# Late x loads over ten turns, 32 channels of x summed on TensorE, VectorE's x sums two channels at a time in PSUM, and the weights' setup ahead of the last three conv turns

## The diff under test

The x loads of half 1's late channels go out in turns 0, 1, 3, 4, 5, 7, 8 and 9 instead of 0 to 7. TensorE sums channels 0 to 31 of half 1 instead of 0 to 23, the last eight after turn 1; its sum now lies in `bank_t`, and ScalarE copies it in turn 2 and no longer ahead of turn 0. VectorE adds the other 32 channels two at a time into a PSUM accumulator instead of four at a time into SBUF. Half 0's `sum_conv(0, 0)` and the others move behind, `centre_weights` and the first `scale_y` go ahead of the last convolution sums, and TensorE's setup matmuls go ahead of turns 28 to 30.

```diff
--- before.py
+++ after.py
@@ -47,10 +47,11 @@
 SQUARES = 4
 PIECES = C // SQUARES
 EARLY_SQUARES = 20
+X_TURNS = (0, 1, 3, 4, 5, 7, 8, 9)
 CHUNK = 8
 BOTH = 2 * SLOT
 
-ON_TENSOR = (C - LOAD, 24)
+ON_TENSOR = (C - LOAD, C // 2)
 QUAD = 4
 GROUP = 8
 GROUPS = C // GROUP
@@ -227,7 +228,8 @@
         bank_o, bank_y = bank_oy[:, 0:512], bank_oy[:, 512:1024]
         bank_h = [pb("bank_h0", 1024), pb("bank_h1", 1024)]
         means = [bank_oy[:, at:at + BOTH] for at in (0, 2 * BOTH)]
-        x_sum = [means[0], bank_h[1][:, 512:512 + BOTH]]
+        x_sum = [means[0], bank_t[:, 0:BOTH]]
+        x_total = bank_tw[:, 0:2 * BOTH].rearrange("p (c q) -> p c q", c=2)
         inverse_x = bank_oy[:, BOTH:2 * BOTH]
         w1_mean, wt_mean, b1_add = bank_y[:, 0:HID], bank_y[:, HID:HID + H], bank_o[:, 0:2]
         assert BOTH < 512 < 2 * BOTH
@@ -693,9 +695,13 @@
                 if g_squares(m, g):
                     for i in (0, CONV_RING):
                         keep_ring(m, g, half, i)
-                        late = g * GROUP + i
-                        if late < HALF:
-                            load_x(act, 1, HALF + late, SQUARES, x_late_in[late // SQUARES])
+                        turn = (g * GROUP + i) // TAP_RING
+                        if turn in X_TURNS:
+                            late = X_TURNS.index(turn)
+                            load_x(act, 1, HALF + late * SQUARES, SQUARES, x_late_in[late])
+                        if turn == 2:
+                            act.wait_ge(x_summed, 2)
+                            nc.scalar.activation(x_part, x_sum[1], ACT.Copy).then_inc(x_part_kept, 1)
                         square_x(EARLY_SQUARES + 2 * g + i // CONV_RING)
                     return
                 with rolled(act, 0, GROUP, CONV_RING) as i:
@@ -707,9 +713,6 @@
             act.wait_ge(bias_in, 16)
             for n in range(PIECES, EARLY_SQUARES):
                 square_x(n)
-            act.wait_ge(x_summed, 2)
-            nc.scalar.activation(x_part, x_sum[1], ACT.Copy).then_inc(x_part_kept, 1)
-
             for g in range(GROUPS):
                 if g == 1:
                     act.wait_ge(square_summed, EARLY_SQUARES)
@@ -851,19 +854,18 @@
 
             def sum_x(start, end):
 
-                chunks = [flat(inner[:, 1, c:c + SQUARES]) for c in range(start, end, SQUARES)]
                 for c in range(start, end, SQUARES):
                     second_x(dve, c)
-                if start == ON_TENSOR[1]:
-                    link(add(x_chunk, chunks[0], chunks[1]))
-                    chunks = chunks[2:]
-                for chunk in chunks:
-                    link(add(x_chunk, x_chunk, chunk))
+                    pairs = [flat(inner[:, 1, k:k + 2]) for k in (c, c + 2)]
+                    if c == ON_TENSOR[1]:
+                        dve.wait_ge(x_part_kept, 1)
+                        link(add(x_total, pairs[0], pairs[1]))
+                    else:
+                        for pair in pairs:
+                            link(add(x_total, x_total, pair))
                 if end == C:
-                    link(add(x_chunk[:, 0:2], x_chunk[:, 0:2], x_chunk[:, 2:4]))
-                    link(add(x_mean, x_chunk[:, 0], x_chunk[:, 1]))
-                    dve.wait_ge(x_part_kept, 1)
-                    link(add(x_mean, x_mean, x_part))
+                    link(add(x_mean, x_total[:, 0], x_part))
+                    link(add(x_mean, x_mean, x_total[:, 1]))
                     link(dve.tensor_scalar(x_mean, x_mean, 1.0 / C, None, ALU.mult))
 
             def sum_x_rest():
@@ -977,7 +979,7 @@
             for n in range(PIECES, EARLY_SQUARES):
                 sum_x2(n)
             scale_weights()
-            x_parts = (24, 32, 40, 52, C)
+            x_parts = (32, 40, 48, 56, C)
             for j in range(3, GROUPS):
                 norm_x(0, j)
                 n = EARLY_SQUARES + 2 * (j - 3)
@@ -985,41 +987,39 @@
                 sum_x2(n + 1)
                 if j > 3:
                     sum_x(x_parts[j - 4], x_parts[j - 3])
-            sum_conv(0, 0)
             sum_x2(NP * PIECES - 2)
             sum_x2(NP * PIECES - 1)
             variance(x_mean, x_variance, x_variance, EPS_CHANNEL, scratch1)
             keep_mean(1)
-            sum_conv(0, 1)
+            sum_conv(0, 0)
             inverse(1, inverse_x, x_variance)
             for j in range(3):
                 norm_x(1, j)
-                sum_conv(0, j + 2)
+                sum_conv(0, j + 1)
             norm_x(1, 3)
+            sum_conv(0, 4)
             sum_conv(0, 5)
             dve.wait_ge(squares_added, 2 * GROUPS)
             dve.tensor_reduce(sums[:, 1, :], square_total.rearrange("p c n -> p n c"), X, ALU.add).then_inc(squares_taken, 1)
             dve.wait_ge(squares_taken, 1)
+            norm_x(1, 4)
             sum_conv(0, 6)
-            norm_x(1, 4)
             sum_conv(0, 7)
             total(sums[:, 0, :], y_total)
             conv_variance(0, y_total[:, 2])
             dve.wait_ge(var_ready, 3)
+            norm_x(1, 5)
             sum_conv(1, 0)
-            norm_x(1, 5)
             sum_conv(1, 1)
-            sum_conv(1, 2)
             norm_x(1, 6)
             norm_x(1, 7)
-            sum_conv(1, 3)
+            for g in range(2, 4):
+                sum_conv(1, g)
             dve.wait_ge(normed1, NP * C)
             dve.memset(t_r, 0.0).then_inc(r_zeroed, 1)
             sum_conv(1, 4)
+            centre_weights()
             inverse(2, r_slots[:, 0], r_slots[:, 0])
-            sum_conv(1, 5)
-            sum_conv(1, 6)
-            centre_weights()
 
             def scale_y(n, kk):
 
@@ -1032,8 +1032,10 @@
                                   r[:, m, n % PAIR_BLOCKS].unsqueeze(3).to_broadcast([P, BT, 2, C]),
                                   ALU.mult).then_inc(y_scaled_ready, 1)
 
-            for n in range(AHEAD):
-                scale_y(n, n)
+            scale_y(0, 0)
+            sum_conv(1, 5)
+            sum_conv(1, 6)
+            scale_y(1, 1)
             sum_conv(1, GROUPS - 1, (0,))
 
             def mean_square(var, done):
@@ -1281,8 +1283,6 @@
                     pe.wait_ge(taps_in[j], (k // TAP_RING) * 16 + 16)
                     if not first:
                         pe.wait_ge(conv_kept, k - CONV_RING + 1)
-                    elif j == CONV_RING - 1:
-                        pe.wait_ge(x_part_kept, 1)
                     for shift in range(2):
                         pe.matmul(conv_out[j], tap_ring[:, j, shift * P:(shift + 1) * P],
                                   strips[:, m, c, :, :, shift:shift + R_OUT], start=(shift == 0), stop=False)
@@ -1292,10 +1292,11 @@
             pe.wait_ge(x_in[0], 16)
             add_x(1, 0, LATE_LOAD, True, False)
             pe.wait_ge(x_in[1], 16)
-            add_x(1, LATE_LOAD, ON_TENSOR[1] - LATE_LOAD, False, True)
+            add_x(1, LATE_LOAD, GROUP, False, False)
             pe.wait_ge(halo_zeroed, 1)
             conv(0, 0, 0, True)
             conv(0, TAP_RING, 1)
+            add_x(1, LATE_LOAD + GROUP, GROUP, False, True)
             with rolled(pe, 2 * TAP_RING, 14 * TAP_RING, CONV_TURN) as i:
                 for t in range(2, 2 + HALO_RING):
                     conv(0, i + (t - 2) * TAP_RING, t)
@@ -1303,7 +1304,7 @@
                 conv(0, t * TAP_RING, t)
 
 
-            with rolled(pe, 0, 15 * TAP_RING, CONV_TURN) as i:
+            with rolled(pe, 0, 12 * TAP_RING, CONV_TURN) as i:
                 for t in range(16, 16 + HALO_RING):
                     conv(1, i + (t - 16) * TAP_RING, t)
 
@@ -1315,6 +1316,9 @@
             for q in range(2):
                 last = pe.matmul(b1_add[:, q:q + 1], w1_raw[0:C, q * P:(q + 1) * P], lnb_col[0:C, :], start=True, stop=True)
             last.then_inc(setup_pe, 1)
+
+            for t in range(28, 31):
+                conv(1, (t - 16) * TAP_RING, t)
 
             def turn_t(tile):
```

## The program it belongs to

```python
x = x + conv_block(_ln_c(x), ...)       # (4, 64, 256, 64); the layer norm is over the 64 channels
#   conv_block: y = depthwise 7x7 conv + bias; y = layer norm over channels, * ln_g + ln_b
#               h = gelu(y @ w1.T + b1); y = (h @ w2.T + b2) * ls
t = _to_tokens(x)                       # 64 channels per token
t = t + ffn(_ln_t(t), ...)              # linear, batch norm, then a scan of sigmoid(wx_t + y @ V.T)

def _ln_c(v, eps=1e-06):
    m = jnp.mean(v, axis=1, keepdims=True)
    s = jnp.var(v, axis=1, keepdims=True)
    return (v - m) / jnp.sqrt(s + eps)
```

## Where the time went without the edit

| what | value |
|---|---|
| time, median of 3 runs | 748.82 us (748.77 to 749.78) |
| profiled execution | 749.64 us, span 747.5 us |
| busy over the span: TensorE, VectorE, ScalarE, GpSimd | 91%, 81%, 66%, 46% |
| TensorE busy, 102 to 141 us (half 0's turns 7 to 13) | 32.43 of 39 us, granted clock 1.00 |
| TensorE busy and clock, 141 to 149 us | 7.51 of 8 us, 0.79 |
| TensorE busy, 155 to 240 us (half 1's turns) | 81.88 of 85 us |
| TensorE busy and clock, 244 to 249 us | 5.00 of 5 us, 0.69 |
| four L1287 matmuls of one channel at full clock | 1.03 us; 1.30 us from one channel to the next |
| VectorE, one add of 128x1056 with nothing in its way | 1.26 to 1.27 us |
| VectorE, last four adds of squares ahead of the variance, from 133.12 us | 5.78 us |
| VectorE, `sum_conv` add into PSUM at 131.85 us | 1.23 us |
| waits of TensorE on taps, turns 0 to 9 | 0.2 to 2.7 us each |

### One profiled run, no edit

One profiled execution on the slowest core, in us unless ns is written; L12 is line 12 of the kernel. 1 busy time (PEld: TensorE's weight loads), 2 busy tenths in 40 slices (PEclk: granted clock), 3 DMA queues, 4 the chain that ended last, 5 costly groups with the idle time before them and its releaser, 6 DMA issues.

```text
span 747.5 us, 12930 instructions
## 1 busy us (share of the span) xinstructions
PE 678.9 (91%) x2955; PEld 397.0 (53%) x2955; DVE 609.0 (81%) x1007; ACT 491.2 (66%) x852; POOL 345.1 (46%) x289
## 2 busy tenths in 40 slices
PE   6987889789998899999999899998999997799991
PEld 5875668577877534444444344443444433566661
DVE  5899789999974678888887788886888887888886
ACT  6445667455665687777777577775777773588881
POOL 1655768296997123223223223222223225029994
PEclk9999999999999999999999999999999999899996
DMA  9958997477776023444444344444444445839994
GB/s 374 370 128 223 241 220 199 114 187 189 201 205 190 2 66 104 130 138 147 140 130 144 114 134 148 134 135 124 131 130 150 129 142 168 330 121 357 419 378 195
DMA packets 77230, 136.08 MB, mean 182 GB/s; under 512 B 14832, under 2 KB 49200, under 8 KB 75904
## 3 DMA queue, kind: packets, MB, share of 16 engines
q1 hardware_dynamic: 69152, 121.26, 49.1%
q0 software_dynamic: 6880, 10.01, 6.2%
q10 hardware_dynamic: 1152, 4.33, 2.2%
HBM read 92.08 MB, written 33.80 MB: 168 GB/s over the span
## 4 chain that ended last, share of the span: by engine, by line
PE 74%; DVE 11%; DMA 8%; issue 4%; ACT 2%; POOL 1%; DVEq 0%; SPq 0%; ACTq 0%; POOLq 0%
PE bank_h L1340 15%; PE bank_oy L1372 15%; PE bank_h L1423 10%; PE bank_h L1287 9%; PE bank_tw L1365 8%; DMA arena<-in_taps 6%; PE bank_h L1289 4%; DVE arena L850 4%; PE bank_oy L1261 4%; PE bank_oy L1330 4%; PE bank_tw L1322 4%; DMA arena<-field 1%; DVE arena L360 1%; DVE arena L1030 1%; DMA field<-in_xa 1%
## 5 line engine op out<-in xcount | busy, mean ns | idle before, releaser
L617 POOL TENSOR_TENSOR arena<-t_var,half 128x8 f32<-128x8 f32 x64 | 105.6, 1650 | 268.2 <-DVE t_var L1046 268.2
L1287 PE MATMUL bank_h<-field,arena 128*128 (+1 forms) x512 | 138.2, 393 | 22.6 <-DMA arena<-in_taps 11.0
L752 ACT ACTIVATE arena<-bank_h,b_all 128x1024 f32<-128x1024 f32 x128 | 136.4, 1130 | 0.0
L1340 PE MATMUL bank_h<-y_t,w_c 64*128 64x512 f32 x512 | 128.3, 620 | 0.6 <-ACT arena L752 0.6
L1372 PE MATMUL bank_oy<-arena,w_s 128*64 128x512 f32 x512 | 124.0, 605 | 0.6 <-DVE arena L1110 0.6
L1287 PEld LDWEIGHTS bank_h<-field,arena 128*128 128x128 f32 x512 | 96.2, 194 | 48.0 <-issue 31.3
L680 ACT ACTIVATE field<-bank_h,dwb 128x256 f32<-128x256 f32 (+1 forms) x128 | 60.6, 474 | 73.1 <-PE bank_h L1289 72.9
L386 POOL DMA_DIRECT2D arena<-field x128 | 78.7, 620 | 48.2 <-PE bank_h L1289 40.1
L1182 DVE SCALAR_TENSOR_TENSOR bank_h<-field,bn,bank_h 128x256 f32<-128x256 f32 (+1 forms) x188 | 76.3, 459 | 13.8 <-PE bank_h L1423 13.1
L360 POOL TENSOR_TENSOR arena<-arena,field 128x1024 f32<-128x1024 f32 x30 | 69.5, 2347 | 26.4 <-ACT field L807 26.4
L1110 DVE SCALAR_TENSOR_TENSOR arena<-bank_oy,cols,arena 128x512 f32<-128x512 f32 x64 | 48.0, 750 | 41.2 <-PE bank_oy L1372 40.8
(11 more groups left out here) (143 smaller groups left out, 1003.4 us busy)
## 6 DMA issues: line engine op xcount, KB each, us to landing
arena<-in_taps SPq DMA_DIRECT2D x128, 192.0 KB, 3.2
arena<-in_x_blocks SPq DMA_DIRECT2D x64, 256.0 KB, 2.6
t_dram<-arena SPq DMA_DIRECT2D x64, 256.0 KB, 2.9
arena<-t_dram SPq DMA_DIRECT2D x32, 512.0 KB, 6.2
out<-arena SPq DMA_DIRECT2D x32, 512.0 KB, 5.1
arena<-r_dram SPq DMA_DIRECT2D x120, 128.0 KB, 2.9
arena<-field POOLq DMA_DIRECT2D x128, 73.5 KB, 3.4
field<-in_xa SPq DMA_DIRECT2D x8, 1056.0 KB, 12.1
```

Source lines behind the costliest of these rows:

```text
L617: pool.tensor_tensor(r, t_var[:, (k - 5) % 4, :].rearrange("p (t g) -> p t g", g=2), half[:].rearrange("p (t g) -> p t g", g=2), ALU.pow). ...
L752: nc.scalar.activation(hidden[:, kk % 2, q, :], bank_h[q][:], ACT.Gelu_apprx_tanh, bias=b1_all[:, q:q + 1]).then_inc(gelu_done, 1)
L1287: pe.matmul(conv_out[j], tap_ring[:, j, shift * P:(shift + 1) * P], strips[:, m, c, :, :, shift:shift + R_OUT], start=(shift == 0), stop=F ...
L1340: last = pe.matmul(bank_h[q][:, g * BLOCK:(g + 1) * BLOCK], w1_c[gp, q * P:(q + 1) * P], y_t[gp, kk, :], start=True, stop=True)
```

## Expected

TensorE was taken to set the pace of both convolution halves, with the change acting where it stands still. 9 + 4.9 - 1.8 = 12.1 us gained, to 736.7 us, range 732.8 to 742.0.

## Timing with the edit

Faster: a run takes 0.68% less time than it did.

The kernel after takes 746.09 us (median of 20 runs, 740.76 to 751.04) against 751.75 us for the kernel before in as many runs beside it: ratio 0.9932, 95% interval 0.9906 to 0.9958. It is faster by 5.7 us, less than half of the 12.1 us forecast, and lies outside the range. The profiled execution took 743.14 us with a span of 741.3 us. Single runs of either kernel scatter by about 10 us, so the trace is read by where each stage begins, and the times carry the verdicts.

The account below looks back on a forecast made before the run.

Parts of the forecast that it names:

- 9 us for the x part: TensorE in both halves: idle 5.38 us removed, nearly all of 2.43 us, and about 1.8 us of low clock.
- The setup, 4.9 us: TensorE's setup three turns earlier: idle 3.15 us for centred weights and scaled block goes, plus about 1.7 us slow matmuls.
- VectorE's x sums cheaper by 7.5 us: VectorE after the last normalisation: 11.2 us of adds become 3.7 us, so half 1's variance could come 7.5 us earlier.
- the last square of x, done at 127.56 us, stays where it is and is the floor: ScalarE's last square, done at 127.56, sets the floor for half 1's variance.
- The stall of 5.38 us: TensorE idle in half 0, out of free PSUM banks while ScalarE awaits VectorE's variance before turn 13; claimed removed.
- the variance at 132 us: Half 1's variance on VectorE, last adds and variance arithmetic included: claimed at about 132 us against 140.2.
- The x loads only move; I count that as nothing: x loads move from turns 2 and 6 to 8 and 9, where TensorE waits on taps instead; counted as nothing.
- Eight extra matmuls, 1.8 us: TensorE's eight extra x-sum matmuls behind turn 1, counted as up to 1.8 us lost.

## Afterwards

### Why the prediction was half right and its size wrong

**The main cause.** What the change gained came from the setup of the weights ahead of the last three turns. With the setup part alone on the kernel before it took 743.41 us against 750.90, ratio 0.9896 (0.9851 to 0.9942); with the x part alone 753.45 against 750.71, ratio 1.0013 (0.9988 to 1.0038). The whole change has 0.9932 (0.9906 to 0.9958). The prediction had counted 9 us for the x part less 1.8 us for its extra matmuls, and 4.9 us for the setup. So the steps that failed are those of the x part.

**The setup, 4.9 us: right.** TensorE had stood idle for 3.15 us while VectorE centred the weights and scaled the first block, and restarted at the lower of its clock levels, the granted clock 0.69 in the 5 us behind it (four matmuls in 1.92 us and not 1.03). After the change VectorE centres the weights at 225.88 us during turn 28 and after, and TensorE turns the first block at 241.50 us with no idle time before it. From turn 21 to the second block it takes 63.38 us where it took 67.72, 4.3 us less; with the setup alone the second block is turned 4.8 us earlier. The time with the setup alone fell by 7.5 us, with an interval of 4.4 to 11.2 us that holds the 4.9.

**VectorE's x sums cheaper by 7.5 us: right as to the work, and the step from there failed.** The prediction priced an add of two channels into PSUM at about 0.7 us; four took 2.96 us. (About 2.5 of the 7.5 us are no saving of columns: the 2.93 us counted for one add of 264 columns stand against 0.43 us for the same size in other rows, so that add had been held up.) The mean of x was ready 5.7 us earlier, at 126.1 us. The next step said that the last square of x, done at 127.56 us, stays where it is and is the floor. It did not stay: it was done at 133.71 us, 6.15 us later, and VectorE waited 1.44 and 5.01 us for squares. ScalarE takes that square behind turn 11, so whatever slows the turns moves it. The variance came 0.4 us earlier and not 7.5. The stall of 5.38 us vanished mostly because the turns before it had become slower: turn 14, which had begun behind the stall at 141.49 us, now began without one at 142.18. Nor would the square at its old place have given the variance at 132 us: from its end to the root it takes 6.0 us, three adds of squares and the variance arithmetic, so about 133.6 us was the floor.

**"The x loads only move; I count that as nothing": wrong.** Loads and taps come over the same DMA engines, whose share was 0.87 to 1.01 in the kernel before over 62 to 110 us, while both ran. With a load in each of turns 0 to 7 TensorE waits 0.2 to 1.3 us at a time, once 2.7 in turn 1. With turns 2 and 6 left out it runs ahead in those, and then meets a longer wait: 1.54 us in turn 4 and 2.58 us in turn 8, at 110 us, after which the granted clock is 0.72 over 110 to 116 us. Here are the kernel after and the same kernel with the loads in turns 0 to 7 and no x sums behind turn 1, each row a stretch with the busy times of TensorE, its weight loads, VectorE, ScalarE and GpSimd, then the granted clock, the DMA share and GB/s:

```profile
104.00:110.00 6.00, 3.23 (x14) 2.19 (x12) 3.38 (x5) 3.33 (x7) 4.53 (x5) 1.00 0.99 234
110.00:116.00 6.00, 5.88 (x19) 4.90 (x20) 5.83 (x4) 2.65 (x6) 3.43 (x5) 0.72 0.65 190
```

```profile
104.00:110.00 6.00, 5.63 (x24) 4.39 (x24) 5.93 (x4) 3.71 (x9) 4.62 (x5) 1.00 1.00 248
110.00:116.00 6.00, 5.51 (x25) 4.85 (x26) 5.76 (x6) 4.16 (x10) 4.84 (x5) 1.00 0.69 182
```

In the first pair TensorE is busy 3.23 of 6 us and then issues only 19 matmuls in 5.88 busy us; in the second it is busy 5.63 and issues 24 and 25. All eight kernels of this study divide the same way: with a load in each of turns 0 to 7 (four kernels) the granted clock is 1.00 in every stretch of 6 us from 68 to 134 us, with turns 2 and 6 left out (the other four) its lowest there is 0.72, 0.72, 0.72 and 0.83. With the loads alone put back the last square started at 129.71 us and not at 132.63. The Trainium skill's page "TensorE: Matmul & The Clock Gate", under "What's actually happening", says that the array's clock is half rate by default and that activity releases it. The trace agrees: behind the wait of 2.27 us in turn 1 four matmuls took 2.08 us and not 1.03. But the length of one wait does not decide it. After the change four took 2.01 us behind a wait of only 0.44 us, with one of 1.27 us just before it, and in the kernel before four took 1.13 us behind a wait of 2.43 us:

```profile
88.73 1.13 PE L1287 MATMUL bank_h<-field,arena 128*128 x4 [1.27 <-DMA arena<-in_taps]
...
90.73 2.01 PE L1287 MATMUL bank_h<-field,arena 128*128 x4 [0.44 <-DMA arena<-in_taps]
```

**Eight extra matmuls, 1.8 us: mis-sized by a factor of two at least.** The kernel before summed 24 channels in 10.84 us, two records a channel:

```profile
33.67 10.84 PE L1261 MATMUL bank_h<-field,ident 128*128 128x264 f32 x48
```

That is 0.45 us each, so eight are 3.6 us; the prediction took half. Put behind a wait on taps they took 5.36 us, at a granted clock of 0.69, and 3.88 to 5.10 us in the other three kernels of this study that have them. But taking them away alone brought the last square only 0.6 us earlier (132.01 us) and 743.22 us, ratio 0.9898 (0.9846 to 0.9950): the taps then took the time. Only with both put back, the loads in turns 0 to 7 and no x sums behind turn 1, did the last square start at 127.43 us, and the kernel took 739.18 us, ratio 0.9845 (0.9801 to 0.9888). The change with its loads and sums left where they were gained 11.7 us. That this is close to the 12.1 forecast for the change as made is in part chance: its variance came at 134.5 us and not at 132, a wait of 3.33 us on a halo was left, and in its trace only 7.8 us were gained up to the second block.

**A gate behind it that the prediction did not look for.** What half 0 gains is not handed on in full. From the variance on VectorE is busy without a pause until it has reduced half 0's squares, and GpSimd, which issues the halos in the same queue as its adds, waits for that. In the kernel before the reduction ended at 175.87 us and GpSimd went on at 176.04; after, at 176.70 and 176.88, since the new order has VectorE's first `sum_conv`, 1.23 us, behind the variance and so ahead of the reduction; that takes back the 0.43 us by which the variance came earlier and 0.8 us more. So turn 21 began at 184.85 us where it had begun at 184.13, behind an idle 3.68 us, although turn 16 had begun 2.0 us earlier. The low clock came with it, here from 186 to 192 us in the kernel before and in the kernel after:

```profile
186.00:192.00 6.00, 6.00 (x29) 5.10 (x27) 5.83 (x6) 4.05 (x10) 5.98 (x6) 1.00 0.76 200
```

```profile
186.00:192.00 6.00, 6.00 (x21) 4.96 (x21) 5.86 (x5) 2.52 (x6) 5.97 (x7) 0.72 0.54 136
```

TensorE is busy throughout both and issues 21 matmuls where it issued 29. The x part alone shows the gate by itself: its variance came at 137.66 us, turn 16 began 4.3 us earlier than before, and after a wait of 3.33 us on the halo and a clock of 0.81 and 0.91 the second block was turned 0.75 us later. With VectorE's sums of groups 4 and 5 moved behind the reduction that wait was gone, and the kernel took 742.09 us, ratio 0.9867 (0.9840 to 0.9895). The row of the kernel before names TensorE as the one that GpSimd waited for; the reduction, which ended 0.17 us before GpSimd went on, shows that it was VectorE (a row of VectorE and one of GpSimd):

```profile
173.94 1.93 DVE L1001 TENSOR_REDUCE arena<-arena 128x256 f32<-128x1024 f32 x1
176.04 2.35 POOL L601 TENSOR_TENSOR arena<-arena 128x1024 f32<-128x1024 f32 x1 [6.13 <-PE bank_h L1289]
```

**What stays open.** The traces account for 3.6 us up to the second block. The 2.6 us behind it in the pair of profiles lie in stages that the change does not touch. From the second block to the scan it took 386.2 to 390.0 us in the eight kernels of this study, and from the second block to the end 491.5 to 495.3 us in the six with the new setup and 495.1 and 495.7 us in the two without. The 2.6 us are taken for scatter; with one profile of each kernel that is likely and not shown. Whether the skipped turns or the two late ones (8 and 9) do the harm was not separated.

### What to carry to other kernels

When a wait ends on two inputs, both have to be moved: making one engine's share cheaper is worth at most the distance to the next arrival, and that arrival has to be followed through the engines that set it, here ScalarE behind TensorE behind taps. A transfer moved to another time is a change of its own where DMA is near its limit; here, spread evenly over the turns, the loads cost many short waits (0.2 to 1.3 us), and with gaps between them a longer one (2.58 us) and the clock with it (0.72). Before counting a gain early in a kernel, look for the next point downstream at which a busy engine's reduction is waited for, and move that as well.

### What the runs showed of the hardware

An add on VectorE with both inputs in SBUF has no fixed price beside GpSimd's work. In the kernel after, VectorE's adds of x by pairs:

```profile
79.20 2.81 DVE L853 TENSOR_TENSOR bank_tw<-field 128x528 f32<-128x528 f32 x1
82.05 1.47 DVE L853 TENSOR_TENSOR bank_tw<-bank_tw,field 128x528 f32<-128x528 f32 x2
...
93.53 2.97 DVE L853 TENSOR_TENSOR bank_tw<-bank_tw,field 128x528 f32<-128x528 f32 x4
...
101.26 3.21 DVE L853 TENSOR_TENSOR arena<-arena 128x1056 f32<-128x1056 f32 x1
```

and GpSimd's adds, whose inputs lie in SBUF, in the same stretch:

```profile
79.07 2.36 POOL L599 TENSOR_TENSOR arena<-arena 128x1024 f32<-128x1024 f32 x1
...
93.40 2.37 POOL L599 TENSOR_TENSOR arena<-arena 128x1024 f32<-128x1024 f32 x1
...
100.98 2.37 POOL L599 TENSOR_TENSOR arena<-arena 128x1024 f32<-128x1024 f32 x1
```

The first add of a pair reads both inputs from SBUF, began 0.13 us behind an add of GpSimd and took 2.81 us; with one input in PSUM the same size took 0.74 us, also in the four adds that began 0.13 us behind an add of GpSimd (2.97 us together). An add of 128x1056 within SBUF that began 0.28 us behind one of GpSimd took 3.21 us, where it takes 1.26 undisturbed. That is a gain of the PSUM accumulator that the prediction had priced only as fewer columns. The Trainium skill's page "SBUF — State Buffer", under "Who interferes with whom", says that a VectorE instruction with two SBUF inputs contends with a GpSimd instruction that reads SBUF, and that the order in which they issue decides who blocks. The rows agree: each held-up add ends behind GpSimd's (82.01 against 81.43 us, 104.47 against 103.35), and those with an input in PSUM are not held up. The order is not always to be seen: in the kernel before, the add of 264 columns at 128.55 us took 2.93 us, although GpSimd's add is shown only from 128.82 us, and starts on GpSimd are rough in a profile.
